# Side-by-side 64-row projections, ring places by order of reading, and three reordered steps in an attention-plus-experts kernel on eight cores

## The chip, the cores and the metric

The kernel runs on the eight cores of one Trainium2 chip. Each core computes 256 of the 2048 rows of the output and exchanges nothing with the others. The metric is the device time of one execution on the slowest core, in microseconds; three runs of the kernel before gave 277.73 to 278.64, median 278.33.

## The reference, cut to what matters

```python
xn = layernorm(x)                                # x: 1 x 2048 x 128
q, k, v = split(xn @ w_qkv.T)                    # 16 heads of 64
q = q * cos + rotate_half(q) * sin + fenc        # fenc = fourier @ w_fproj.T + b_fproj
k = k * cos + rotate_half(k) * sin + fenc
attn = softmax(q @ k.T * 64 ** -0.5)             # every row sees all 2048 keys
out = (attn @ v) @ w_out.T + b_out
# feed-forward on the same xn: gates = softmax(xn @ w_router.T), the best 2 of 8 experts,
# each with a capacity of 320 tokens; hidden = silu(xn @ w_gate.T)
y = sum_e combine[:, e] * (hidden @ w_down[e].T)
result = x + out + y
```

## The kernel before, in words

**Order.** All engines walk one list of events, `EVENTS`, each doing its own share of every event, in order; semaphores tie the shares together. `START` is a hand-written beginning; then `make_plan` lays out 64 turns. Heads go in pairs, p = 0 to 7, and pair p has the turns 8p to 8p+7. In every turn `t` the event `("S", t)` makes the scores of two key blocks of 128 keys for both heads (function `scores`), ScalarE takes their exponential, GpSimd adds it to running sums, and `("O", t)` multiplies it with the values (function `values`). The O events of two turns stand together in the even turns. Beside this, the turns of pair p prepare pair p+1 and the later value blocks.

**Precision.** A product of two float32 operands is made of three fp32r products: high times high, high times low, low times high (function `three`). So there are high and low parts of the input (`xh`, `xl`), of the weights (`wh`, `wl`, `wvh`, `wvl`), of the keys (`kh`, `kl`) and of the queries (`qh`, `ql`).

**Keys.** A chunk is 512 keys, four to a pair; chunk (p, c) lies in one of two PSUM banks `k_banks`. `kk` fills the bank: three matmuls of 128 rows by 512 columns. VectorE follows: `k_sin` (L911), the product with `cos` in place (L912), the sum with `fenc` (L917). SyncE moves `k_sin` with four transfers into `k_turn` (L427), turned by rows. One odd turn later `kf` adds `k_turn` to the bank on VectorE (L924), and ScalarE casts the result to `kh` (L738). Then `kl` on VectorE (L930) writes the low part and frees the bank: `kk` of the chunk after next waits for it (`wait_low`). The last low part of a pair, chunk 3, is placed in the pair's eighth turn, after the maxima.

**Maxima.** The exponential is taken relative to a maximum per query. `mx` events multiply 128 queries with a chunk's high keys (two matmuls of 64 rows by 512 columns, one for each head, on the two halves of the array's rows), and VectorE reduces each to a maximum (L944). After the last of a pair, VectorE makes `mwide` (L955), TensorE turns it (`mq`, two matmuls of 128 rows), ScalarE copies it (L756), and the next pair's scores need that copy.

**Values, queries.** `v` fills one ring bank with two blocks of 128 keys by 256 values: six matmuls of 128 rows by 256 columns; ScalarE copies it (L762). `qp` makes the next pair's queries and their turned form (2 x 3 matmuls of 128 rows by 256 columns) into one ring bank; VectorE multiplies them with `sin` and `cos` (L938, L939), GpSimd sums them.

**Ring.** Three PSUM banks serve `mx`, `v`, `qp`, `mq`, `fe`, `den`, `pj`, `hd`, `ct` and `ex`. The n-th event in order takes bank n modulo 3, and TensorE waits ahead of it until the event three before has been read (`wait_read`); the first of a pair of `mx` or `pj` waits for both banks.

**Turns of a head pair.** The order in turns 16 to 23, pair 2, is:

```
16: S, mx mx, O O, oc, fold, kl            20: S, mx mx, O O, kl
17: S, mx mx, kf, kk, v                    21: S, mx mx, kf, qp, qs, kk, v
18: S, mx mx, O O, den, kl                 22: S, mx mx, O O, wn, qh
19: pj pj, S, mx mx, kf, wh, wl, kk, v     23: mx mx, S, kl, v, mq, kf, ql, kk
```

`den` and `pj` are the row sums and the output projection of the pair before, `wh` and `wl` the next weights' high part (ScalarE) and low part (GpSimd, L1021). All matmuls have line L451, the helper `mm`; so the profile's rows are told apart by their tiles and shapes.

## Time and profile before

| | value |
|---|---|
| median of 3 runs | 278.33 us |
| the profiled execution | 278.31 us |
| its span (slowest core, core 0) | 276.5 us |
| spans of the other cores | 271.8 to 274.1 us |
| mean granted TensorE clock, core 0 | 0.988 |
| PE (matmul) busy | 257.0 us, 93% |
| VectorE busy | 214.7 us, 78% |
| GpSimd busy | 175.2 us, 63% |
| ScalarE busy | 138.2 us, 50% |

The span goes from the first to the last instruction on the core; the execution's time is 1.8 us longer. PE is TensorE's matmuls, PEld its weight loads, DVE is VectorE, ACT ScalarE, POOL GpSimd, SPq the queue of SyncE in which transfers are issued. A matmul's end is modelled, and successive ones overlap: the distance from start to start is what one costs.

### The profile page before, as it was taken

Reading aid. Unit: us, or ns where it says so; the run is one execution under the profiler, and the core shown is the slowest. Engines: PE = TensorE matmul, PEld = TensorE weight load, DVE = VectorE, ACT = ScalarE, POOL = GpSimd, SP = SyncE. Lnnn points to the kernel's source line nnn. Section 1 sums busy time; section 2 is a strip of 40 time slices with the busy share of each in tenths; the row PEclk is TensorE's granted clock in tenths of the full one; section 3 lists DMA queues with packets and bytes.
Section 4 is the critical chain, followed back from the end, with each engine's and each line's share of the span. In section 5 each row is a group of like instructions: output and inputs, shape, how many; then the busy total and the mean of one; then the engine's idle time right before and its main releaser. Section 6 shows DMA issues by size and latency. Waiting matters only on the chain.

```text
span 276.5 us, 6258 instructions; the slowest of 8 cores (271.8 to 276.5 us)
## 1 busy us (share of the span) xinstructions
PE 257.0 (93%) x2369; PEld 190.2 (69%) x2369; DVE 214.7 (78%) x425; ACT 138.2 (50%) x252; POOL 175.2 (63%) x118
## 2 busy tenths in 40 slices
PE   7299888899899999999999999999999999899994
PEld 7275546677578767876787678777776776577463
DVE  0778586798887898789878987898779878569472
ACT  2257557454446455545554555455556454555121
POOL 0204503468859985998599859985898677633810
PEclk9779999999999999999999999999999999999999
DMA  5996003511221121113111221122111115000000
GB/s 128 281 276 223 7 1 80 155 29 34 68 58 33 31 76 43 36 29 72 44 36 34 70 50 28 40 66 49 30 40 38 42 42 172 20 0 2 0 4 19
DMA packets 10573, 17.20 MB, mean 62 GB/s; under 512 B 2502, under 2 KB 4264, under 8 KB 10288
## 3 DMA queue, kind: packets, MB, share of 16 engines
q1 hardware_dynamic: 10544, 16.81, 23.6%
q8 instruction: 19, 0.31, 0.5%
q14 instruction: 10, 0.08, 0.1%
HBM read 9.33 MB, written 0.13 MB: 34 GB/s over the span
## 4 chain that ended last, share of the span: by engine, by line
PE 72%; DVE 15%; issue 5%; DMA 4%; ACT 2%; SPq 1%; DVEq 0%; ACTq 0%
PE ring L451 21%; PE scores_at L451 21%; PE oT L451 20%; PE k_bank L451 9%; DVE mparts L944 5%; DMA probs<-in_x 2%; DMA k_turn<-k_sin 2%; DVE k_bank L924 1%; DVE kl L930 1%; SPq L427 1%; DVE cos L837 1%; DVE probs L821 1%; DVE k_sin L911 1%; ACT v L764 1%; DVE k_bank L912 0%
## 5 line engine op out<-in xcount | busy, mean ns | idle before, releaser
L367 POOL TENSOR_TENSOR sums<-sums,probs 128x1024 f32<-128x1024 f32 x45 | 107.2, 2383 | 26.3 <-ACT probs L678 23.8
L944 DVE TENSOR_REDUCE mparts<-ring 128x1 f32<-128x512 f32 x128 | 82.2, 684 | 25.0 <-PE ring L451 24.4
L678 ACT ACTIVATE probs<-scores_at 128x1024 f32<-128x1024 f32 x64 | 66.1, 1033 | 57.4 <-PE scores_at L451 57.4
L451 PE MATMUL oT<-probs,v 128*64 128x256 f32 x512 | 62.5, 385 | 0.0
L451 PEld LDWEIGHTS oT<-probs,v 128*64 128x64 f32 x512 | 33.8, 136 | 21.0 <-issue 6.6
L451 PE MATMUL scores_at<-qh,kh 64*128 64x256 f32 x256 | 41.9, 322 | 0.8 <-ACT mq L756 0.5
L451 PE MATMUL scores_at<-qh,kl 64*128 64x256 f32 x256 | 36.4, 279 | 0.0
L451 PE MATMUL scores_at<-ql,kh 64*128 64x256 f32 x256 | 36.3, 278 | 0.0
L451 PE MATMUL scores_at<-mq,share 64*128 64x256 f32 x256 | 36.1, 277 | 0.0
L451 PEld LDWEIGHTS scores_at<-qh,kh 64*128 64x128 f32 x256 | 24.3, 184 | 14.6 <-issue 12.0
L738 ACT CAST kh<-k_bank 128x512 fp32r<-128x512 f32 x32 | 18.9, 591 | 28.1 <-DVE k_bank L924 23.5
L451 PE MATMUL ring<-kh,qh 64*128 64x512 f32 x128 | 28.7, 442 | 3.9 <-ACT logits L765 1.7
L367 POOL TENSOR_TENSOR sums<-probs 128x1024 f32<-128x1024 f32 x7 | 16.7, 2390 | 17.0 <-ACT probs L678 17.0
L451 PEld LDWEIGHTS scores_at<-ql,kh 64*128 64x128 f32 x256 | 24.4, 186 | 0.3
L451 PEld LDWEIGHTS scores_at<-mq,share 64*128 64x128 f32 x256 | 24.5, 186 | 0.0
L451 PEld LDWEIGHTS scores_at<-qh,kl 64*128 64x128 f32 x256 | 24.4, 186 | 0.0
L912 DVE TENSOR_TENSOR k_bank<-k_bank,cos 128x512 f32<-128x512 f32 x32 | 22.1, 690 | 1.6 <-PE k_bank L451 1.5
L924 DVE TENSOR_TENSOR k_bank<-k_bank,k_turn 128x512 f32<-128x512 f32 x28 | 19.4, 693 | 3.7 <-DMA k_turn<-k_sin 3.7
L911 DVE TENSOR_TENSOR k_sin<-k_bank,swapped 128x512 f32<-128x512 f32 x28 | 19.2, 684 | 3.3 <-PE k_bank L451 3.3
L917 DVE TENSOR_TENSOR k_bank<-k_bank,fenc 128x512 f32<-128x512 f32 x28 | 19.6, 700 | 1.2
L451 PEld LDWEIGHTS ring<-kh,qh 64*128 64x128 f32 x128 | 12.3, 184 | 11.7 <-DVE mparts L944 6.8
L451 PE MATMUL ring<-wvh,xh 128*128 128x256 f32 (+1 forms) x64 | 19.2, 299 | 1.0 <-DVE mparts L944 0.9
(131 smaller groups left out, 427.7 us busy)
## 6 DMA issues: line engine op xcount, KB each, us to landing
k_turn<-k_sin SPq DMA_DIRECT2D x112, 64.0 KB, 2.1
w_raw<-in_w SPq DMA_DIRECT2D x6, 192.0 KB, 2.7
probs<-in_x SPq DMA_DIRECT2D x4, 256.0 KB, 6.6
cos<-in_cos SPq DMA_DIRECT2D x4, 256.0 KB, 10.7
sin<-in_sin SPq DMA_DIRECT2D x4, 256.0 KB, 11.5
swapped<-in_swapped SPq DMA_DIRECT2D x1, 1024.0 KB, 14.8
swapped<-in_wd SPq DMA_DIRECT2D x1, 1024.0 KB, 5.0
probs<-in_four SPq DMA_DIRECT2D x4, 196.0 KB
```

The lines of the kernel that those rows point to most:

```text
L367: eng.tensor_tensor(to, to if n > 1 else old, new, ALU.add).then_inc(summed, 1)
L427: sp.dma_start(k_turns[n % 2][to:to + DH // 2, :], k_sins[n % 2][DH * h + 1 - half:DH * (h + 1):2, :])\
L451: return pe.matmul(o, l, r, start=start, stop=stop, skip_group_check=True)
L678: act.activation(probs[:, t % SLOTS, :, :, :].rearrange("p a b c -> p (a b c)"), scores_at[:, :, :].rearrange("p a b -> p (a b)"), ACT.Exp ...
L738: act.copy(kh[p % 2][:, CHUNK * c:CHUNK * (c + 1)], k_banks[n % 2][:, :]).then_inc(k_high_done, 1)
L764: act.copy(v[g % 2][:, s, :], to[:, 0:GROUP * P])
L821: ins = dve.tensor_scalar(x[:, b, :], x[:, b, :], mean_var[:, b, 0:1], stats[:, 2, b:b + 1], ALU.subtract, ALU.mult)
L911: dve.tensor_tensor(k_sins[n % 2][:, :], k, swapped[:, at], ALU.mult).then_inc(k_sined, 1)
L912: dve.tensor_tensor(k, k, cos[:, at], ALU.mult).then_inc(k_roped, 1)
L917: dve.tensor_tensor(k, k, fenc[:, at], ALU.add).then_inc(k_fenced, 1)
L924: dve.tensor_tensor(k, k, k_turns[n % 2][:, :], ALU.add).then_inc(k_summed, 1)
L944: dve.tensor_reduce(mparts[:, OWN_BLOCKS * h + i_q, c:c + 1], to[:, :], AX.X, ALU.max).then_inc(emptied["dve"], 1)
```

## The change

Four things change.

- **Side by side.** From turn 3 on, in each odd turn that has one `kk` and one `v` of the first three value groups (turns 3, 5, 7, ... 39, 19 of them), keys and values are each split along the 128 rows that are summed over. A first event `ka` takes the upper 64 rows for the keys and the lower 64 for the values, alternating matmul by matmul (2 x 3 x 2 matmuls of 64 rows by 256 columns), and a second, `kk`, takes the halves the other way round, after a wait for the first (`half_done`). `qp` of pairs 2 to 6 is split in the same way (`qa`, ahead of S, and `qr`, behind it), into two ring banks; `mq` of pairs 1 to 5 becomes `mr` and `mq`, one half each, in two ring banks, with two copies on ScalarE.
- **Order in these turns.** `kf` stands ahead of `ka` and the two `mx` (in the eighth turns it stays behind); the queries' VectorE work stands ahead of `kf`. `v` stands last.
- **The last low part.** `kl` of chunk 3 of pairs 1 to 5 moves from the eighth turn to the seventh, ahead of the last maxima.
- **Ring places.** An event takes the bank whose present holder comes first in the list, and waits for that holder's reading. Two slices of values move: `v 0 6` from turn 3 to 5, `v 0 7` from turn 5 to 7.

The turns of pair 2 become:

```
16: S, mx mx, O O, oc, fold, kl            20: S, mx mx, O O, kl
17: S, kf, ka, mx mx, kk, v                21: qa, S, qr, qp, kf, ka, mx mx, qs, kk, v
18: S, mx mx, O O, den, kl                 22: S, mx mx, O O, kl, wn, qh
19: pj pj, S, kf, ka, mx mx, wh, wl, kk, v 23: mx mx, S, ka, mr, mq, kf, ql, kk, v
```

```diff
@@ -50,7 +50,7 @@
 
 
 READER = {"xt": "act", "rk": "dve", "hd": "dve", "qp": "dve", "fe": "act", "mx": "dve", "mq": "turn",
-          "v": "act", "ct": "dve", "ex": "dve", "den": "dve", "pj": "dve"}
+          "mr": "turn", "qr": "dve", "v": "act", "ct": "dve", "ex": "dve", "den": "dve", "pj": "dve"}
 RING_SLOTS = 3
 LAST_GROUP = PAIRS // GROUP - 1
 
@@ -107,7 +107,8 @@
 MAX_AT = ((-8, 0, 0), (-7, 0, 1), (-6, 1, 0), (-5, 1, 1), (-4, 2, 0), (-3, 2, 1), (-2, 3, 0), (-1, 3, 1))
 FIRST_MAX_AT = ((-7, 0, 0), (-6, 0, 1), (-5, 1, 0), (-5, 1, 1), (-4, 2, 0), (-3, 2, 1), (-2, 3, 0), (-1, 3, 1))
 MAX_TURNED_AT = -1
-FIRST_VALUES_AT = (0, 0, 0, 1, 1, 3, 3, 5)
+FIRST_VALUES_AT = (0, 0, 0, 1, 1, 3, 5, 7)
+JOINT_FROM, JOINT_GROUPS = 3, (0, 1, 2)
 
 VALUES_AT = 1 - TURNS
 DEN_AT, PROJ_AT = TURNS + 2, TURNS + 3
@@ -127,7 +128,7 @@
         b = TURNS * p
         for c in range(CHUNKS):
             at(full, b + (WAVES_AT, FIRST_WAVES_AT)[p == 1][c], "kf", p, c)
-            if c < CHUNKS - 1:
+            if c < CHUNKS - 1 or p < PAIRS - 2:
                 at(full, b + (LEFT_AT, FIRST_LEFT_AT)[p == 1][c], "kl", p, c)
             else:
                 at(cols, b + MAX_TURNED_AT, "kl", p, c)
@@ -194,7 +195,37 @@
 
             full.get(t, []).sort(key=lambda ev: ev[0] not in ("fe", "v", "qs", "qh"))
         plan[t] = rows.get(t, []) + cols.get(t, []) + full.get(t, [])
+        if t >= JOINT_FROM and t % 2 and joint_values(full.get(t, [])):
+            plan[t] = side_by_side(t, rows[t], cols.get(t, []), full[t], early)
     return plan
+
+
+def joint_values(full):
+
+    found = [ev for ev in full if ev[0] == "v" and ev[1] in JOINT_GROUPS]
+    return found[0] if len(found) == 1 and any(ev[0] == "kk" for ev in full) else None
+
+
+def side_by_side(t, rows, cols, full, early):
+
+    values = joint_values(full)
+    keys = next(ev for ev in full if ev[0] == "kk")
+    turned = [ev for ev in full if ev[0] == "mq"]
+    queries = [ev for ev in full if ev[0] == "qp"]
+    rest = [ev for ev in full if ev[0] not in ("v", "kk", "mq", "qp")]
+    maxima = [ev for ev in rows if ev[0] == "mx" and ev not in early]
+    row = [ev for ev in rows if ev not in maxima]
+    for ev in queries:
+        at = row.index(("S", t))
+        row[at:at + 1] = [("qa", ev[1]), ("S", t), ("qr", ev[1]), ev]
+    start = ("ka", *keys[1:], *values[1:])
+    if turned:
+        row = maxima + row + cols + [start, ("mr", turned[0][1]), turned[0]]
+    else:
+        sums = [ev for ev in rest if ev[0] == "kf"]
+        rest = [ev for ev in rest if ev not in sums]
+        row = row + sums + [start] + maxima + cols
+    return row + rest + [keys, values]
 
 
 PLAN = make_plan()
@@ -217,8 +248,37 @@
 ACT_EVENTS = values_last(EVENTS)
 FILLS = [ev for ev in EVENTS if ev[0] in READER]
 FILL = {ev: n for n, ev in enumerate(FILLS)}
-RING = [ev for ev in EVENTS if in_ring(ev)]
-PLACE = {ev: n for n, ev in enumerate(RING)}
+JOINT = {ev[1:3]: ("v", *ev[3:5]) for ev in EVENTS if ev[0] == "ka"}
+HALVES = [ev for ev in EVENTS if ev[0] in ("ka", "qa")]
+HALVED = {ev[1] for ev in EVENTS if ev[0] == "qa"}
+TURNED_BY_HALVES = {ev[1] for ev in EVENTS if ev[0] == "mr"}
+
+
+def ring_order():
+
+    out = []
+    for ev in EVENTS:
+        if ev[0] == "ka":
+            out.append(JOINT[ev[1:3]])
+        elif ev[0] == "qa":
+            out += [("qp", ev[1]), ("qr", ev[1])]
+        elif in_ring(ev) and ev not in out:
+            out.append(ev)
+    return out
+
+
+def ring_places():
+
+    place, prior = {}, {}
+    held = [None] * RING_SLOTS
+    for ev in ring_order():
+        at = min(range(RING_SLOTS), key=lambda i: (-1 if held[i] is None else EVENTS.index(held[i]), i))
+        place[ev], prior[ev] = at, held[at]
+        held[at] = ev
+    return place, prior
+
+
+PLACE, PRIOR = ring_places()
 
 
 def is_full(ev):
...
@@ -502,6 +562,49 @@
                                   probs[:, t % SLOTS, h, j, :], start=(b == 0), stop=(b == BLOCKS - 1))
                 last.then_inc(values_done, 1)
 
+            def wait_place(ev):
+                if PRIOR[ev] is not None:
+                    wait_read(pe, PRIOR[ev])
+
+            def keys_and_values(p, c, first):
+
+                _, g, s = JOINT[p, c]
+                k, to = k_banks[(CHUNKS * p + c) % 2], slot(JOINT[p, c])
+                w_k, w_v = slice(P * K, P * (K + 1)), slice(GROUP * P * g, GROUP * P * (g + 1))
+                of_keys, of_values = ROWS if first else ROWS[::-1]
+                high, low = wh[p % 2], wl[p % 2]
+                for j in range(V_BLOCKS[g]):
+                    to_k, to_v = (t[:, OWN * j:OWN * (j + 1)] for t in (k, to))
+                    at = slice(CHUNK * c + OWN * j, CHUNK * c + OWN * (j + 1))
+                    b = slice(P * (V_BLOCKS[g] * s + j), P * (V_BLOCKS[g] * s + j + 1))
+                    for n, (w, x_k, x_v, u) in enumerate(((high, xh, xh, wvh), (high, xl, xh, wvl), (low, xh, xl, wvh))):
+                        start, stop = first and n == 0 and j == 0, not first and n == 2
+                        if first:
+                            mm(to_k, w[of_keys, w_k], x_k[of_keys, at], start, stop)
+                        last_v = mm(to_v, x_v[of_values, b], u[of_values, w_v], start, stop)
+                        if first:
+                            last = last_v
+                        else:
+                            last_k = mm(to_k, w[of_keys, w_k], x_k[of_keys, at], start, stop)
+                if first:
+                    last.then_inc(half_done, 1)
+                else:
+                    last_v.then_inc(filled, 1)
+                    last_k.then_inc(k_filled, 1)
+
+            def query_halves(p, first):
+
+                to, to_turned = slot(("qp", p)), slot(("qr", p))
+                upper, lower = ((to, Q), (to_turned, RQ)) if first else ((to_turned, RQ), (to, Q))
+                high, low = wh[p % 2], wl[p % 2]
+                for n, (w, part) in enumerate(((high, xh), (high, xl), (low, xh))):
+                    for row, (o, f) in zip(ROWS, (upper, lower)):
+                        last = mm(o[:, 0:OWN], w[row, P * f:P * (f + 1)], part[row, 0:OWN], first and n == 0, not first and n == 2)
+                        if not first and n == 2:
+                            last.then_inc(filled, 1)
+                if first:
+                    last.then_inc(half_done, 1)
+
             def waves(to, at):
                 return mm(to, wf[0:FROWS, :], four[0:FROWS, at], start=False, stop=False)
 
@@ -516,11 +619,9 @@
             def fill(ev):
                 kind, to = ev[0], slot(ev)
                 if in_ring(ev):
-                    i = PLACE[ev]
-                    if (kind == "mx" and ev[4] == 0 or kind == "pj" and ev[2] == 0) and i + 1 >= RING_SLOTS:
-                        wait_read(pe, RING[i + 1 - RING_SLOTS])
-                    if i >= RING_SLOTS:
-                        wait_read(pe, RING[i - RING_SLOTS])
+                    if (kind == "mx" and ev[4] == 0 or kind == "pj" and ev[2] == 0):
+                        wait_place((*ev[:-1], 1))
+                    wait_place(ev)
                 if ev == ("xt", 0):
                     pe.wait_ge(consts_set, 1)
                 for _ in range(WARM.get(ev, 0)):
@@ -630,8 +731,47 @@
                 elif kind == "O":
                     values(ev[1])
                 elif kind == "dn":
-                    wait_read(pe, RING[PLACE[("den", PAIRS - 1)] - RING_SLOTS])
+                    wait_place(("den", PAIRS - 1))
                     folded_sums(PAIRS - 1, slot(("den", PAIRS - 1)), False)
+                elif kind == "ka":
+                    _, p, c, g, s = ev
+                    n = CHUNKS * p + c
+                    wait_place(("v", g, s))
+                    if c == 0:
+                        pe.wait_ge(wl_done, p + 1)
+                    wait_low(pe, n - 2)
+                    if g == 0:
+                        pe.wait_ge(wvl_done, 1)
+                        wait_read(pe, ("xt", s // 2))
+                    keys_and_values(p, c, True)
+                elif kind == "kk" and ev[1:] in JOINT:
+                    pe.wait_ge(half_done, 1 + HALVES.index(("ka", *ev[1:], *JOINT[ev[1:]][1:])))
+                    keys_and_values(ev[1], ev[2], False)
+                elif kind == "v" and ev in JOINT.values():
+                    continue
+                elif kind == "qa":
+                    wait_place(("qp", ev[1]))
+                    wait_place(("qr", ev[1]))
+                    pe.wait_ge(wl_done, ev[1] + 1)
+                    query_halves(ev[1], True)
+                elif kind == "qr":
+                    pe.wait_ge(half_done, 1 + HALVES.index(("qa", ev[1])))
+                    query_halves(ev[1], False)
+                elif kind == "qp" and ev[1] in HALVED:
+                    continue
+                elif kind == "mr":
+                    p = ev[1]
+                    wait_place(ev)
+                    wait_place(("mq", p))
+                    pe.wait_ge(mwide_ready, p + 1)
+                    for i_q in range(OWN_BLOCKS):
+                        at = slice(DH * i_q, DH * (i_q + 1))
+                        for row, to in zip(ROWS, (slot(ev), slot(("mq", p)))):
+                            last = mm(to[:, at], mwide[row, i_q, :, :].rearrange("p h r -> p (h r)"), minus[row, row])
+                            if i_q == OWN_BLOCKS - 1:
+                                last.then_inc(filled, 1)
+                elif kind == "mq" and ev[1] in TURNED_BY_HALVES:
+                    continue
                 elif kind in READER:
                     fill(ev)
                 elif kind == "xl" and ev[1]:
@@ -749,6 +889,12 @@
                     if p >= QSETS:
                         act.wait_ge(scores_done, TURNS * (p - QSETS + 1))
                     act.copy(qh[p % QSETS][:, :], q_sum[:, :]).then_inc(q_high_done, 1)
+                elif kind == "mr" or kind == "mq" and ev[1] in TURNED_BY_HALVES:
+                    p, h = ev[1], kind == "mq"
+                    if p >= 2:
+                        act.wait_ge(scores_done, TURNS * (p - 1))
+                    of_half = mq[p % 2][:, :].rearrange("p (i q) -> p i q", i=OWN_BLOCKS)[:, :, DH * h:DH * (h + 1)]
+                    act.copy(of_half, to[:, 0:P].rearrange("p (i q) -> p i q", i=OWN_BLOCKS)).then_inc(emptied["turn"], 1)
                 elif kind == "mq":
                     p = ev[1]
                     if p >= 2:
@@ -928,6 +1074,11 @@
                     at = slice(CHUNK * c, CHUNK * (c + 1))
                     dve.wait_ge(k_high_done, n + 1)
                     dve.tensor_tensor(kl[p % 2][:, at], k_banks[n % 2][:, :], kh[p % 2][:, at].bitcast(F32), ALU.subtract).then_inc(k_rest_done, 1)
+                elif kind == "qr":
+                    dve.wait_ge(q_low_done, ev[1])
+                    dve.tensor_tensor(q_turn[:, :], to[:, 0:OWN], sin[:, 0:OWN], ALU.mult).then_inc(emptied["dve"], 1)
+                elif kind == "qp" and ev[1] in HALVED:
+                    dve.tensor_tensor(q_sum[:, :], to[:, 0:OWN], cos[:, 0:OWN], ALU.mult).then_inc(emptied["dve"], 1)
                 elif kind == "qp":
                     p = ev[1]
                     if p:
```

## Rows read from the trace of the kernel before

**Rows 1.** Stretches: window, its us, busy PE, PEld, DVE, ACT, POOL, clock, DMA, GB/s

```profile
101.51:129.32 27.81, 27.62 (x277) 20.91 (x276) 23.95 (x41) 14.80 (x25) 22.40 (x15) 1.00 0.20 47
```

**Rows 2.** Timeline of TensorE, turns 17 to 19: start, length, engine, line, operation, tiles

```profile
104.77 0.38 PE L451 MATMUL scores_at<-qh,kh 64*128 64x256 f32 x2
...
105.82 0.40 PE L451 MATMUL ring<-kh,qh 64*128 64x512 f32 x2
...
106.14 0.50 PE L451 MATMUL k_bank<-xh,wh 128*128 128x512 f32 x1
...
107.73 0.39 PE L451 MATMUL scores_at<-qh,kh 64*128 64x256 f32 x2
...
107.96 0.28 PE L451 MATMUL scores_at<-ql,kh 64*128 64x256 f32 x2
108.08 0.28 PE L451 MATMUL scores_at<-qh,kl 64*128 64x256 f32 x2
...
109.34 1.95 PE L451 MATMUL oT<-probs,v 128*64 128x256 f32 x16
...
111.63 0.71 PE L451 MATMUL ring<-wo,o_raw 64*128 64x128 f32 x8
...
112.10 0.37 PE L451 MATMUL scores_at<-qh,kh 64*128 64x256 f32 x2
```

**Rows 3.** Timeline of ScalarE and VectorE in the same stretch

```profile
106.02 1.03 ACT L678 ACTIVATE probs<-scores_at 128x1024 f32<-128x1024 f32 x1 [0.77 <-PE scores_at L451]
...
106.25 1.29 DVE L944 TENSOR_REDUCE mparts<-ring 128x1 f32<-128x512 f32 x2 [0.81 <-PE ring L451]
...
107.46 0.69 DVE L924 TENSOR_TENSOR k_bank<-k_bank,k_turn 128x512 f32<-128x512 f32 x1
...
108.05 0.68 DVE L911 TENSOR_TENSOR k_sin<-k_bank,swapped 128x512 f32<-128x512 f32 x1
...
109.98 1.28 DVE L944 TENSOR_REDUCE mparts<-ring 128x1 f32<-128x512 f32 x2
...
111.97 0.69 DVE L930 TENSOR_TENSOR kl<-k_bank,kh 128x512 fp32r<-128x512 f32 x1
```

**Rows 4.** Timeline of TensorE, GpSimd and VectorE, turns 20 to 24

```profile
116.67 1.95 PE L451 MATMUL oT<-probs,v 128*64 128x256 f32 x16
...
117.02 1.00 POOL L1021 TENSOR_TENSOR wl<-w_raw,wh 128x384 fp32r<-128x384 f32 x1
...
118.55 0.39 PE L451 MATMUL scores_at<-qh,kh 64*128 64x256 f32 x2
...
122.05 0.41 DVE L938 TENSOR_TENSOR q_turn<-ring,sin 128x256 f32<-128x256 f32 x1
...
124.64 2.68 DVE L944 TENSOR_REDUCE mparts<-ring 128x1 f32<-128x512 f32 x4
...
127.35 0.42 DVE L955 TENSOR_TENSOR mwide<-mlead,mparts 128x256 fp32r<-128x256 f32 x1
...
127.69 0.68 DVE L930 TENSOR_TENSOR kl<-k_bank,kh 128x512 fp32r<-128x512 f32 x1
...
129.32 0.39 PE L451 MATMUL scores_at<-qh,kh 64*128 64x256 f32 x2
```

**Rows 5.** The `k_turn` transfers of two chunks: forms and first and last start, then issue to landing

```profile
L427 SPq DMA_DIRECT2D k_turn<-k_sin x4: 467/596/1245, 102.3 to 104.8; - x4
DMA to landing us min/median/max: 2.1/2.5/2.8
...
L427 SPq DMA_DIRECT2D k_turn<-k_sin x4: 462/594/595, 108.8 to 110.5; - x4
DMA to landing us min/median/max: 2.0/2.1/2.1
```

**Rows 6.** Timeline of TensorE, first score matmuls of turns 3 and 8

```profile
55.69 0.28 PE L451 MATMUL scores_at<-qh,kh 64*128 64x256 f32 x2
...
73.70 0.39 PE L451 MATMUL scores_at<-qh,kh 64*128 64x256 f32 x2
```

More of the change, by code:

```diff
@@ L314, in block_kernel @@
         wh_done, wl_done, wvh_done, wvl_done = sem("wh_done"), sem("wl_done"), sem("wvh_done"), sem("wvl_done")
-        filled = sem("ring_filled")
+        filled, half_done = sem("ring_filled"), sem("half_done")
         emptied = {"low": sem("ring_read_low"), "dve": sem("ring_read_dve"), "act": sem("ring_read_act"), "turn": sem("ring_read_turn")}
@@ L330, in slot @@
         def slot(ev):
-            return scores_at[:, ev[1] % 2, :] if ev[0] == "xt" else ring[PLACE[ev] % RING_SLOTS]
+            return scores_at[:, ev[1] % 2, :] if ev[0] == "xt" else ring[PLACE[ev]]
         def wait_low(eng, n):
```

## The prediction

> **What bounds the kernel now.** I read the busy shares first, then the stretches, then the timeline of one head pair, engine by engine. A head pair takes 27.81 us, and in it matmuls are busy 27.62 us, VectorE 23.95, GpSimd 22.40 [rows 1]. The four pairs of turns 8 to 39 have this same length, so what is found for one counts four times. TensorE's idle share looks like nothing, but its busy time holds stalls and mode changes: a score pair (two matmuls of 64 rows by 256 columns) follows the next at 0.12 us, while the first pair after a 128-row matmul stands 0.23 us before its successor [rows 2]. So each change between 64 and 128 rows costs 0.11 us there, and about 0.09 us more at the last matmul before it. VectorE has 3.9 us free per pair, and it is in order: whether TensorE's gain arrives depends on where these 3.9 us lie.
>
> **The change part by part, in us.** One head pair is worked out, with zero at the first score matmul of its first turn. Unit costs: score turn 8 x 0.118 = 0.95, and 1.05 if it follows another mode [rows 2]; two maxima 0.24 on TensorE, 0.33 with a mode change behind; O 1.88 (116.67 to 118.55) [rows 4]; from a maximum's matmul to its reduction 0.43 (105.82 to 106.25); two reductions 1.21, `kf` 0.59, the three key operations 1.93 (108.05 to 109.98) [rows 2, 3]; `kl` 0.6, as the others on 512 columns.
>
> Side by side, no row shows it. It replaces 3 matmuls of 512 and 6 of 256 columns by 24 of 64 rows and 256 columns. The nearest row is the score pair: 12 pairs x 0.118 = 1.42, against 1.59 measured for keys and values with the change of mode behind them (106.14 to 107.73) [rows 2]. Bounds: 1.39, the 1.59 without its 0.2 of mode changes, and 12 x 0.236 = 2.83 if the two of a pair did not overlap. I take 1.42, since scores have the same shape and also alternate between two banks. An odd turn then lasts 1.05 + 0.71 (`ka`) + 0.24 + 0.71 (`kk`) = 2.71 against 2.96, and the even turn behind it loses another 0.1: 0.36 per odd turn, and over 19 of them 6.8 us, if TensorE alone decided.
>
> It does not. In the changed turn VectorE has to do `kf`, two reductions, then `k_sin`, `cos`, `fenc`, then the even turn's two reductions and `kl`, and each link hangs on the other engine:
>
> - Turn 16: S at 0, O at 1.28, turn 17 at 3.16 (3.26 before). `k_sin` at 0.05, reductions 1.96 to 3.17, `kl` to 3.77.
> - Turn 17: `kf` now comes before the maxima, and needs `k_turn`. On time, a chunk's last transfer lands 4.6 after `k_sin` starts (108.05, last issue 110.5, 2.1 to landing) [rows 3, 5], so `kf` starts at 4.71. `ka` runs 4.21 to 4.92, the maxima's matmuls follow, their reductions run 5.35 to 6.55, `k_sin` from 6.55. S of turn 18 at 5.87.
> - Turn 18: the next reductions start only at 6.55 + 1.93 = 8.49. `pj` needs both of their ring banks, read by 9.78, where it could have gone at 9.44 (2.29 behind O, 109.34 to 111.63); with 0.1 for the signal and 0.47 for `pj` [rows 2] turn 19 starts at 10.35.
> - Turn 19: S 1.03, `ka` 0.71, 0.43 to the reduction: 12.53. `kf` before it is free (landed 11.15). `k_sin` at 13.73. Turn 20 at 13.04.
> - Turn 20 and 21: reductions at 15.67; `qa` needs the first one's bank, so 16.45 instead of 16.2; S at 16.91, `qr` behind it, VectorE's two query products (0.41 each, overlapping) [rows 4] from 18.41, where VectorE has been idle since 17.47. The maxima take the banks of the queries, so they wait for both products: 19.25. GpSimd's `wl` (117.02 to 118.02) [rows 4], needed by `qa`, follows `pj` and comes out at 16.3: no cost, but only 0.1 of cover. From there VectorE is never idle: `kf`, two reductions, `k_sin` at 21.05, turn 22's two, `kl`, turn 23's two, `mwide` at 26.1.
> - Turn 23: before, `mwide` came 2.7 behind the first of four reductions, `kl` behind it, and the last `kk` waited for that `kl` [rows 4]. That wait is gone, but `kl` now stands in front of `mwide` and delays it by 0.6. From `mwide` to turn 24 it was 1.97 (127.35 to 129.32) [rows 4]; without the wait and with the two halves and two copies I take 1.6 (bounds 1.46, TensorE alone, and 1.97). Turn 24 starts at 27.7.
>
> So a pair takes 27.70 where it took 27.81. TensorE now has 2.5 us of stalls in it, in front of `pj`, `qa`, the maxima of turns 21 and 23, and `mr`. Four pairs give 0.44, and 0.1 in turn 40.
>
> Pair 0 differs: turn 3 had two slices of values (12 matmuls, 1.4) and now has one beside the keys, so turn 4 can start 1.2 earlier; by the same working VectorE's chain eats 0.45 of it until turn 8, which started 18.01 us behind turn 3 [rows 6]. Gain 0.75. All on-time gains: 1.3 us.
>
> Against it stands what `kf`'s new place exposes. Landings are not all on time: one chunk's first issue is at 102.3, its last at 104.8, landing 106.9, 4.6 behind the first issue; another's are 108.8, 110.5 and 112.6, 3.8 behind [rows 5]. Before, two reductions stood ahead of `kf` and hid the 0.7. Now, in turn 17 and its kind, it falls on the chain in full; in the other odd turns the first 0.7 is still hidden. Read in this way, nine of the 24 chunks of pairs 2 to 7 land late, up to 1.3; the two shown are the two kinds. With one in three late in four such turns (4 x 0.375 x 0.85 = 1.3) and some 0.5 from the other twelve, the cost is 1.8 (bounds 0 and 4 x 1.3 = 5.2). Other costs, at nothing: ring waits other than those named end before their turn; the issues of the four transfers keep their order; transfers of weights are unmoved; the instruction count of TensorE rises by about 300 matmuls, hidden as they are issued beside running ones.
>
> Sum against the profiled execution, 278.31 (276.5 of span and 1.8 around it; 0.02 from the median): - 1.3 + 1.8 = + 0.5, so 278.8.
>
> A rule speaks against the change. The score rows show two weight loads and two matmuls each 0.12 us [rows 2]. The Trainium skill, "TensorE: Matmul & The Clock Gate", section "LDWEIGHTS (loading the stationary operand)", has a weight load take the number of columns over 1.2 GHz, whatever the rows: an estimate of 107 ns for each of 24 loads, where there were 9. By that alone, with loads one behind the other, a joint turn would need 2.56 us instead of 1.42, and the kernel about 300 us. The same page, in "The mechanism" of row and column tiling, lets loads overlap when their row groups differ, as they do here; the trace agrees with that, at 0.12 us a pair.
>
> **The rivals.** *B, TensorE's gain passes through.* For it: 93% of matmul time against 78% for VectorE, 3.9 us free on VectorE per pair. Against it: my schedule finds this free time used by waits for TensorE and transfers. Full effect 16 x 0.36 + 0.8 = 6.6 us, 271.7; half of it, 275, is this case's likeliest. *C, slower by exposed transfers.* The mechanism is `kf` ahead of the maxima: from a mean lateness of about 0.35 per odd turn on, the cost exceeds the gain. If the first odd turn of each pair is always late by 0.85 and two of the others by 0.4, it is 4 x 1.65 = 6.6, less 1.3: 283.6; with half of that lateness beyond A's 1.8, 281.2. For it: the new order leaves 0 us of slack in turn 17. Against: most landings are on time. *D, pairs do not overlap* in the new use (keys and values share no operand, unlike scores, where both come from the same tiles): 19 x 1.4 = 27 us, 305. The rows speak against it. *E, the change does not do what it says:* the drain of modes stays because `O` still changes it in even turns; that is counted.
>
> **How the numbers follow.** A measurement of this kernel tells 0.3%, 0.83 us, from no change. Forecast A, coupled engines, 278.8 with its own range 277.3 to 280.3: 0.60, of which faster 0.05, same 0.36, slower 0.19. B 0.27, all faster. C 0.11 and D 0.02, slower. That gives 0.32, 0.36 and 0.32. The range 275.0 to 281.0 leaves out about half of B's full effect, the worse half of C, and D.
>
> **What would show it.** Right: score pitch 0.12 in `ka`; a pair of 27.5 to 28.3 us with VectorE still about 23.9 busy; TensorE idle in front of `pj`, `qa` and `mr`; VectorE waiting for `k_turn` at L924 many times, where it is now hardly ever. Wrong: a pair under 27 us (B), or a joint turn's `ka` over 0.8 us (D); a forecast of late landings is wrong if L924's waits for transfers sum to more than 6 or less than 2 us beyond turn 17's built-in one.

## The result and the profile after

Over 14 runs each on the same chips the changed kernel takes 280.94 us (279.19 to 282.96) and the kernel before 278.49 (277.73 to 279.57); the ratio is 1.0083, with a 95% interval of 1.0055 to 1.0112. Now and then an execution of either kernel falls into a slower state with a lower clock on some cores; ratios and intervals, here and below, leave those out. So the change makes the kernel slower by 2.3 us. The median lies in the stated range, 275.0 to 281.0, but by 0.06 us only, and six of the 14 runs lie above it: that it lies inside is luck. The likeliest case had 0.5 us and a range of its own up to 280.3, which the result left on the slow side. The profiled execution of the changed kernel took 279.19 us, the fastest of its 14.

The page of the changed kernel has these rows: the span, the busy times, and the shares of the chain that ended last (the work followed back from the last instruction, at each step to what released it), by engine and by line. The last row is that chain's in the kernel before.

```profile
span 277.4 us, 6931 instructions; the slowest of 8 cores (273.6 to 277.4 us)
PE 251.0 (90%) x2694; PEld 191.9 (69%) x2694; DVE 213.5 (77%) x425; ACT 138.8 (50%) x257; POOL 175.4 (63%) x118
...
PE 41%; DVE 33%; DMA 9%; issue 8%; SPq 6%; ACT 2%; DVEq 0%; ACTq 0%
PE ring L511 15%; DVE mparts L1095 14%; PE scores_at L511 11%; PE oT L511 10%; DMA k_turn<-k_sin 7%; SPq L487 6%; PE k_bank L511 5%; DVE k_sin L1057 4%; DVE k_bank L1070 3%; DVE k_bank L1058 3%; DMA probs<-in_x 2%; DVE k_bank L1063 2%; DVE mwide L1106 1%; DVE cos L983 1%; ACT v L910 1%
...
PE 72%; DVE 15%; issue 5%; DMA 4%; ACT 2%; SPq 1%; DVEq 0%; ACTq 0%
```

TensorE is busy for 6 us less than before. Its share of the chain fell from 72% to 41%; VectorE's rose from 15% to 33%, that of transfers from 4% to 9%, that of SyncE's queue from 1% to 6%. The work became lighter on the engine that is busiest, and the chain left that engine.

The four head pairs of turns 8 to 39 as stretches (the window, its length, busy PE, PEld, DVE, ACT and POOL, clock, share of transfers, GB/s), to be held against the 27.81 us of [rows 1]:

```profile
70.63:100.23 29.60, 26.80 (x349) 21.43 (x346) 23.91 (x41) 14.85 (x26) 23.08 (x16) 1.00 0.20 47
100.23:129.41 29.18, 26.56 (x349) 21.37 (x346) 23.93 (x41) 14.94 (x26) 22.40 (x15) 1.00 0.19 44
129.41:158.09 28.68, 26.60 (x349) 21.41 (x346) 23.95 (x41) 14.96 (x26) 22.44 (x15) 1.00 0.19 46
158.09:185.94 27.85, 26.31 (x349) 21.32 (x346) 24.03 (x41) 15.05 (x26) 22.42 (x15) 1.00 0.20 47
```

In the kernel before, the four were equal on the profiled core. Now they are 29.60, 29.18, 28.68 and 27.85, while PE's busy time fell from 27.62 to 26.3 to 26.8 and VectorE's stayed at 23.9 to 24.0. The last pair is what the changed order costs when nothing is late. The question is what the other three have in addition.

The waits of the changed kernel (us in total, times, longest), and the last row from the kernel before:

```profile
PEld ring L511 <- DVE mparts L1095: 19.8, 29, 1.3
...
DVE k_bank L1070 <- DMA k_turn<-k_sin: 14.2, 12, 2.3
...
PE ring L511 <- DVE mparts L1095: 7.9, 18, 1.1
...
PE ring L511 <- DVE mwide L1106: 3.8, 6, 0.7
...
DVE k_bank L924 <- DMA k_turn<-k_sin: 3.7, 2, 2.0
```

L1070 is `kf`. It waited for `k_turn` 12 times and 14.2 us in all, 10.9 of them in turns 8 to 39; in the kernel before that row, with `kf` on L924, was 3.7 us, in two waits, both before turn 8.

Turns 16 to 19 of the slow second pair, on its timeline (start, length, engine, line, operation, tiles, and in brackets the idle time ahead and what ended it), with `kf`'s transfers below:

```profile
100.46 0.69 DVE L1057 TENSOR_TENSOR k_sin<-k_bank,swapped 128x512 f32<-128x512 f32 x1 [0.78 <-PE k_bank L511]
...
103.42 0.38 PE L511 MATMUL scores_at<-qh,kh 64*128 64x256 f32 x2
...
104.47 0.31 PE L511 MATMUL k_bank<-xh,wh 64*128 64x256 f32 x1
...
105.21 0.42 PE L511 MATMUL ring<-kh,qh 64*128 64x512 f32 x2
...
106.27 0.29 PE L511 MATMUL scores_at<-qh,kh 64*128 64x256 f32 x2
...
106.50 0.70 DVE L1070 TENSOR_TENSOR k_bank<-k_bank,k_turn 128x512 f32<-128x512 f32 x1 [2.22 <-DMA k_turn<-k_sin]
...
107.11 1.28 DVE L1095 TENSOR_REDUCE mparts<-ring 128x1 f32<-128x512 f32 x2
...
107.23 0.58 ACT L878 CAST kh<-k_bank 128x512 fp32r<-128x512 f32 x1 [1.53 <-DVE k_bank L1070]
...
108.44 0.50 PE L511 MATMUL ring<-kh,qh 64*128 64x512 f32 x2 [1.06 <-DVE mparts L1095]
...
110.23 1.28 DVE L1095 TENSOR_REDUCE mparts<-ring 128x1 f32<-128x512 f32 x2
...
111.56 0.72 PE L511 MATMUL ring<-wo,o_raw 64*128 64x128 f32 x8 [0.33 <-DVE mparts L1095]
...
112.03 0.36 PE L511 MATMUL scores_at<-qh,kh 64*128 64x256 f32 x2
```

```profile
L487 SPq DMA_DIRECT2D k_turn<-k_sin x4: 467/594/1922, 101.2 to 104.3; - x4
DMA to landing us min/median/max: 2.1/2.6/3.5
```

`k_sin` of this chunk starts at 100.46. The first of its four transfers is issued at 101.2 and the last at 104.3, one issue having taken 1.92 us instead of 0.6, and the last lands 2.1 later, at 106.4: the late kind of [rows 5], and worse. `kf` starts at 106.50 after 2.22 us of idle VectorE. By then TensorE has done `ka`, both maxima (105.21) and `kk`, and has begun the scores of turn 18 (106.27). But the reductions, queued behind `kf`, run only at 107.11, so the ring banks come free late: the maxima of turn 18 wait 1.06 us to 108.44, O behind them, `pj` waits again for the reductions of 110.23, and turn 19 starts at 112.03. Turn 18 is 5.77 us long. In [rows 2] it was 4.37, and in the undisturbed pair of this kernel it is 4.43.

### The profile page after: what moved, and what is told of

The parts are those of the page before. It is cut to its first block, busy times and chain, and to the rows that moved or that the text cites. A ratio compares the mean times of both kernels' runs of the same rounds, so it can differ in the third digit from the quotient of the medians.

```text
span 277.4 us, 6931 instructions; the slowest of 8 cores (273.6 to 277.4 us)
## 1 busy us (share of the span) xinstructions
PE 251.0 (90%) x2694; PEld 191.9 (69%) x2694; DVE 213.5 (77%) x425; ACT 138.8 (50%) x257; POOL 175.4 (63%) x118
## 4 chain that ended last, share of the span: by engine, by line
PE 41%; DVE 33%; DMA 9%; issue 8%; SPq 6%; ACT 2%; DVEq 0%; ACTq 0%
PE ring L511 15%; DVE mparts L1095 14%; PE scores_at L511 11%; PE oT L511 10%; DMA k_turn<-k_sin 7%; SPq L487 6%; PE k_bank L511 5%; DVE k_sin L1057 4%; DVE k_bank L1070 3%; DVE k_bank L1058 3%; DMA probs<-in_x 2%; DVE k_bank L1063 2%; DVE mwide L1106 1%; DVE cos L983 1%; ACT v L910 1%
## 5 line engine op out<-in xcount | busy, mean ns | idle before, releaser
L511 PE MATMUL scores_at<-qh,kh 64*128 64x256 f32 x256 | 40.1, 303 | 0.8 <-issue 0.5
L511 PE MATMUL scores_at<-mq,share 64*128 64x256 f32 x256 | 36.9, 278 | 0.0
L511 PE MATMUL ring<-wvh,xh 64*128 64x256 f32 (+2 forms) x102 | 31.0, 304 | 0.9 <-DVE mparts L1095 0.9
L511 PEld LDWEIGHTS scores_at<-qh,kh 64*128 64x128 f32 x256 | 25.0, 185 | 8.6 <-issue 7.5
L511 PE MATMUL k_bank<-xh,wh 64*128 64x256 f32 (+1 forms) x89 | 28.9, 325 | 1.6 <-DVE xl L1037 1.5
L1070 DVE TENSOR_TENSOR k_bank<-k_bank,k_turn 128x512 f32<-128x512 f32 x28 | 19.5, 695 | 14.2 <-DMA k_turn<-k_sin 14.2
L878 ACT CAST kh<-k_bank 128x512 fp32r<-128x512 f32 x32 | 19.0, 593 | 20.8 <-DVE k_bank L1070 16.1
L511 PE MATMUL ring<-wvh,xl 64*128 64x256 f32 (+2 forms) x102 | 28.4, 278 | 0.0
L511 PE MATMUL ring<-wvl,xh 64*128 64x256 f32 (+2 forms) x102 | 28.3, 278 | 0.0
L511 PE MATMUL k_bank<-xl,wh 64*128 64x256 f32 (+1 forms) x89 | 26.5, 297 | 0.0
L511 PE MATMUL k_bank<-xh,wl 64*128 64x256 f32 (+1 forms) x89 | 26.4, 296 | 0.0
L511 PEld LDWEIGHTS scores_at<-ql,kh 64*128 64x128 f32 x256 | 25.1, 186 | 0.3
```

The source lines that it names most:

```text
L511: return pe.matmul(o, l, r, start=start, stop=stop, skip_group_check=True)
L878: act.copy(kh[p % 2][:, CHUNK * c:CHUNK * (c + 1)], k_banks[n % 2][:, :]).then_inc(k_high_done, 1)
L1070: dve.tensor_tensor(k, k, k_turns[n % 2][:, :], ALU.add).then_inc(k_summed, 1)
```

## The experiments

Each was timed beside the kernel before on its own chip; ratios are to that, with the 95% interval in brackets. "Pair" is the distance between first score matmuls eight turns apart. Over the eight cores, the pairs of turns 8 to 39 lie between 27.80 and 28.47 in the kernel before, median 27.82, and between 27.78 and 29.60 in the changed one, median 28.44. A pair is called undisturbed where no landing was late in it.

**e1 and e2: the transfers taken away, after and before.** The edit in both, with the waits for `turn_here` at the two places on VectorE:

```diff
-                if kind == "kk" and ev[1]:
-                    ...
-                            sp.dma_start(k_turns[n % 2][to:to + DH // 2, :], k_sins[n % 2][...])\
-                              .then_inc(turn_here[n % 2], 16)
```

> The changed kernel without the four k_turn transfers of each chunk of pairs 1 to 7 and without the waits for them: kf adds whatever k_turn held, so the keys are wrong from pair 1 on. Theory (late landings, exposed because kf now stands ahead of the maxima, make the change slow): the pairs of turns 8 to 31, 29.60, 29.18 and 28.68 us in the changed kernel, all fall to the 27.85 of its undisturbed fourth pair; L1070 waits for nothing. The total is about 275.5, of which some 2.5 come from turns 1 and 2, where transfers were waited for before too. Rival (two ring banks instead of three, or the split matmuls, cost by themselves): the pairs stay above 28.5.

> The kernel before without the same transfers and waits; keys wrong from pair 1 on. Theory: pairs stay 27.81, since every late landing was hidden; the total falls only by what turns 1 and 2 waited, to about 276, that is 0.5 above the changed kernel without transfers. Rival (TensorE's gain is real and only lateness hides it): the changed kernel without transfers is 4 us or more faster than this one.

Measured: e1 0.9927 (0.9896 to 0.9958), 277.35 us; e2 0.9967 (0.9931 to 1.0004), 278.41 us. The stretches of the four pairs of e1, and the first two of e2:

```profile
73.70:101.44 27.74, 26.32 (x349) 21.34 (x346) 23.85 (x41) 15.08 (x26) 23.14 (x16) 1.00 0.03 9
101.44:129.17 27.73, 26.32 (x348) 21.34 (x346) 23.85 (x41) 15.07 (x26) 22.44 (x15) 1.00 0.03 9
129.17:156.90 27.73, 26.32 (x348) 21.34 (x346) 23.85 (x41) 15.07 (x26) 22.44 (x15) 1.00 0.03 9
156.90:184.64 27.74, 26.33 (x349) 21.34 (x346) 23.85 (x41) 15.08 (x26) 22.45 (x15) 1.00 0.03 9
```

```profile
73.79:101.59 27.80, 27.63 (x277) 20.95 (x277) 23.93 (x41) 14.68 (x25) 23.05 (x16) 1.00 0.03 9
101.59:129.40 27.81, 27.62 (x277) 20.90 (x276) 23.93 (x41) 14.80 (x25) 22.40 (x15) 1.00 0.03 9
```

All of e1's pairs are 27.73 or 27.74, on every core within 27.72 to 27.76. The unevenness of the changed kernel is gone with the transfers, and the same removal did nothing to these pairs of the kernel before (27.80 and 27.81). It did little there altogether: on five of its eight cores the last pair is 28.15 to 28.47 with the transfers, because `kf` of turn 31 waits for a late landing (0.97 us on core 4), and this goes too; from turn 8 to turn 40 the median core loses 111.64 - 111.26 = 0.38 us to lateness. The landings on time are gone from e1 as well, but they cost little: the last pair of the changed kernel, with all its transfers, is 27.78 to 27.87 on seven of the eight cores. So the loss is late landings, and the rival that split matmuls or ring banks cost by themselves falls. The other rival falls too: without any lateness TensorE's lighter work is worth 0.08 us per pair, not 1.4. The expected totals were 1.9 and 2.4 us too low, since turns 1 and 2 were held up by more than transfers: in the kernel before, turn 1 went from 5.39 to 5.17 us only and turn 2 from 4.81 to 4.03, and on most cores turn 2 was at 4.02 already.

**e3: maxima ahead again, in all odd turns without queries.**

```diff
-        row = row + sums + [start] + maxima + cols
+        if queries:
+            row = row + sums + [start] + maxima + cols
+        else:
+            row = row + maxima + sums + [start] + cols
```

> The changed kernel, but in odd turns without queries the order is S, mx mx, kf, ka, kk, as before for VectorE (maxima ahead of kf), so kk follows ka directly and waits for its last matmul (0.3). Theory: late landings are hidden again except in the query turns; an on-time pair is 28.1 because of the half_done wait and the later high keys, but every pair has it; total about 279.0. Rival (the order of kf and maxima is not what costs): total 281 to 282, with pairs still uneven.

Measured: 1.0133 (1.0091 to 1.0175), 282.89 us. The total missed the expectation by almost 4 us. Pairs did become more even (median 28.57, the lowest 28.31), but at a higher level than the 28.1 expected. Turn by turn, in its undisturbed pairs, the first odd turn and the even one behind it cost only 0.17 us more than in e1 together (3.03 + 4.29 against 2.84 + 4.31), while the second odd turn costs 3.31 against 2.78, of which the even turn behind it gives back 0.13 (3.61 against 3.74). That split decided the later experiments: the order is cheap in one odd turn and dear in the other.

**e4: kf behind the maxima, ka still ahead of them.**

```diff
-        row = row + sums + [start] + maxima + cols
+        row = row + [start] + maxima + sums + cols
```

> The changed kernel, but kf behind the two maxima of the odd turns, with ka still ahead of them: S, ka, mx mx, kf, kk. Theory: landings are hidden, but kf no longer fits into VectorE's gap and the high keys come about 1.2 us later than the even turn's maxima want them; pairs about 29.3, all alike, total about 283. Rival (undoing the order simply undoes the loss): pairs below 28, total 278 or less.

Measured: 1.0381 (1.0326 to 1.0435), 290.22 us; pairs 30.33, alike. The direction was expected, its size was not: 2.6 us per pair above e1 instead of 1.6. The timeline of the first odd turn and the next:

```profile
110.08 1.29 DVE L1095 TENSOR_REDUCE mparts<-ring 128x1 f32<-128x512 f32 x2 [1.36 <-PE ring L511]
...
111.29 0.69 DVE L1070 TENSOR_TENSOR k_bank<-k_bank,k_turn 128x512 f32<-128x512 f32 x1
...
112.01 0.59 ACT L878 CAST kh<-k_bank 128x512 fp32r<-128x512 f32 x1 [1.86 <-DVE k_bank L1070]
...
112.74 0.50 PE L511 MATMUL ring<-kh,qh 64*128 64x512 f32 x2 [0.92 <-ACT kh L878]
```

The reductions of the maxima start at 110.08, because `ka` stands ahead of their matmuls, `kf` follows at 111.29, the high keys are cast at 112.01, and the maxima of the next turn wait 0.92 us for them. So `kf` ahead of the maxima is not a mistake in itself: with `ka` in front it is the only early place for it.

**e5, e6, e7: where side by side pays.** e5 leaves the turns with queries as they were before, e6 also puts the maxima first in the first odd turn of a pair, e7 also leaves the eighth turns, with `kl` behind `mwide`, as they were.

```diff
-        if t >= JOINT_FROM and t % 2 and joint_values(full.get(t, [])):
+        if t >= JOINT_FROM and t % 2 and joint_values(full.get(t, [])) and not any(ev[0] == "qp" for ev in full[t]):
...
+        if t % TURNS == 1:                                      # e6 and e7
+            row = row + maxima + sums + [start] + cols
```

```diff
-... and not any(ev[0] == "qp" for ev in full[t]):
+... and t % TURNS in (1, 3):                                    # e7
...
-            if c < CHUNKS - 1 or p < PAIRS - 2:
+            if c < CHUNKS - 1:
```

> The changed kernel with the query turns (5, 13, 21, 29, 37) left as they were before: S, mx mx, kf, qp in one bank with 128 rows, kk, v. Theory (on VectorE the split queries open a gap of 0.9 us ahead of its chain of the turns 21 to 23): an on-time pair falls from 27.73 to 27.0, and late landings still cost what they do in turns 17 and 19; total about 277.8. Rival (TensorE's own work sets the pair, which is 0.36 more with this turn's mode changes back): pairs rise to 28.1, total 282.

> As e5, and in the first odd turn of each pair (9, 17, 25, 33) the maxima stand ahead of kf and ka; the other odd turns as changed. Theory: there the gap in which VectorE waits for the landing is as long as the one in which it waits for the maxima, so the order costs only 0.2 us and hides a late landing whole: pairs 27.2, all alike, total about 275.8, below the kernel before. Rival (the half_done wait costs more than the lateness): no better than e5.

> As e6, but the eighth turns too are as before: kl of chunk 3 behind mwide, mq whole, keys and values with 128 rows. So only two of four odd turns are side by side. Theory: mwide comes 0.6 earlier because kl no longer stands in front of it, and from mwide to the next score it is 1.97 instead of 1.6: pairs 0.1 to 0.25 shorter than in e6, total about 275.2. Rival (the more turns side by side the better): 0.4 per pair longer than e6, 277.4.

Measured: e5 0.9932 (0.9905 to 0.9959), 277.15 us; e6 0.9873 (0.9836 to 0.9910), 275.29; e7 0.9888 (0.9848 to 0.9928), 275.77. e5 and e6 came out within 0.7 us of what was expected; undisturbed pairs are 27.11 in e5 and 27.22 in e6. A part of what they gain on the changed kernel lies in pair 0: turns 3 to 7 take 16.63 and 16.69 us on the median core, where the changed kernel takes 17.40. e6 is the best kernel of this study, 3.5 us below the kernel before by the ratio and with runs that spread over 0.6 us only. e7 does not differ from e6 (undisturbed pair 27.27), so both its reasons are not borne out: in e6's undisturbed pairs turn 23 already lasts 3.48 us, and 3.50 in the kernel before. The pairs of e6 on its slowest core, then its turns 17 and 18, and in the last row `kf` of turn 29:

```profile
72.04:99.27 27.23, 26.51 (x328) 21.19 (x325) 23.94 (x41) 14.84 (x26) 23.22 (x16) 1.00 0.22 51
99.27:126.75 27.48, 26.64 (x327) 21.24 (x325) 24.02 (x41) 14.81 (x26) 22.49 (x15) 1.00 0.20 47
126.75:154.67 27.92, 26.93 (x328) 21.36 (x325) 24.03 (x41) 14.77 (x26) 22.48 (x15) 1.00 0.21 47
154.67:181.97 27.30, 26.49 (x327) 21.16 (x325) 24.03 (x41) 14.85 (x26) 22.31 (x15) 1.00 0.21 47
```

```profile
102.47 0.38 PE L514 MATMUL scores_at<-qh,kh 64*128 64x256 f32 x2
...
103.52 0.39 PE L514 MATMUL ring<-kh,qh 64*128 64x512 f32 x2
...
103.94 1.29 DVE L1098 TENSOR_REDUCE mparts<-ring 128x1 f32<-128x512 f32 x2 [0.63 <-PE ring L514]
...
105.15 0.69 DVE L1073 TENSOR_TENSOR k_bank<-k_bank,k_turn 128x512 f32<-128x512 f32 x1
...
105.49 0.28 PE L514 MATMUL scores_at<-qh,kh 64*128 64x256 f32 x2
...
105.87 0.59 ACT L881 CAST kh<-k_bank 128x512 fp32r<-128x512 f32 x1 [1.12 <-DVE k_bank L1073]
...
106.60 0.49 PE L514 MATMUL ring<-kh,qh 64*128 64x512 f32 x2
...
146.78 0.70 DVE L1073 TENSOR_TENSOR k_bank<-k_bank,k_turn 128x512 f32<-128x512 f32 x1 [0.60 <-DMA k_turn<-k_sin]
```

Here the matmuls of the maxima start at 103.52 and the reductions at 103.94. `kf` at 105.15 begins without a wait, and the next maxima's matmuls start at 106.60, only about 0.16 us behind the end of the scores, held by the high keys cast from 105.87 on. In the timeline of the changed kernel above, the same gap of VectorE (from `kl` to the reductions) was spent waiting for a landing; here it is spent waiting for the maxima, and what lands late, lands during the reductions. The uneven rest (27.48 and 27.92) comes from turns 21 to 23 and 29 to 31. There `kf` stands behind the maxima as in the kernel before, yet waits for `k_turn`, 0.60 us in turn 29: the expectation that all pairs are alike did not hold, and why these landings are no longer hidden was not tested.

**e8: ring places in turn.**

```diff
-        at = min(range(RING_SLOTS), key=lambda i: (-1 if held[i] is None else EVENTS.index(held[i]), i))
+        at = len(place) % RING_SLOTS
```

> The changed kernel with the ring places in turn, modulo 3, instead of by order of reading. Theory: on-time pairs stay 27.7 to 27.9; after a late landing the even turn's maxima wait for one reduction of the odd turn instead of two, so each late landing costs up to 0.6 less; total about 280.0. Rival (the new ring places are what costs): pairs all fall below 27.8 and the total to 278.

Measured: 1.0133 (1.0090 to 1.0177), 282.44 us, not better than the changed kernel; both theory and rival had it faster. Its shortest pair is 27.92 and turn 18 behind a late landing still lasts 5.2 us:

```profile
107.74 0.70 DVE L1070 TENSOR_TENSOR k_bank<-k_bank,k_turn 128x512 f32<-128x512 f32 x1 [1.69 <-DMA k_turn<-k_sin]
...
108.35 1.28 DVE L1095 TENSOR_REDUCE mparts<-ring 128x1 f32<-128x512 f32 x2
...
108.48 0.59 ACT L878 CAST kh<-k_bank 128x512 fp32r<-128x512 f32 x1 [0.95 <-DVE k_bank L1070]
108.96 0.59 ACT L908 COPY v<-ring 128x512 f32<-128x512 f32 x1
...
109.65 0.50 PE L511 MATMUL ring<-kh,qh 64*128 64x512 f32 x2 [0.47 <-DVE mparts L1095]
```

With places in turn, the next maxima wait for the bank of `v`, and ScalarE copies that (L908, to 109.55) only after it has cast the high keys (L878, from 108.48), which in turn needs the late `kf` of 107.74. One wait took the place of the other. The brackets name VectorE, though the first reduction, which had the other bank, was over at about 109.03; what ended the wait was, by the order of ring places, the copy.

**e9 and e10: two parts of the change alone, on the kernel before.**

```diff
+        if t >= 3 and t % 2 and t < TURNS * (PAIRS - 3) + 1 and t % TURNS != TURNS - 1:      # e9
+            sums = [ev for ev in plan[t] if ev[0] == "kf"]
+            plan[t] = [ev for ev in plan[t] if ev not in sums]
+            at = plan[t].index(("S", t)) + 1
+            plan[t][at:at] = sums
...
-            if c < CHUNKS - 1:                                                               # e10
+            if c < CHUNKS - 1 or p < PAIRS - 2:
```

> The kernel before with one part of the change alone: in turns 3 to 37 that are odd and not the eighth of a pair, kf stands ahead of the two maxima. No split matmuls, old ring places. Theory: on time, kf fits into the gap in which VectorE waits for the maxima, and pairs stay 27.8; a late landing in the first odd turn now costs 0.3 to 1.0, so the total rises by about 1 us, to 280.0 against 279.0. Rival (late landings cost only where TensorE has become quicker): no change, within 0.3 us.

> The kernel before with another part alone: kl of chunk 3 of pairs 1 to 5 in the seventh turn, ahead of the last maxima. Theory: kk in the eighth turn no longer waits for it, but mwide comes 0.6 later, and the pair gets 0.2 to 0.3 longer: total 1.2 us more. Rival (the wait was the bound): pairs 0.3 shorter, total 1.3 less.

Measured: e9 1.0129 (1.0085 to 1.0173), 282.47 us; e10 0.9989 (0.9960 to 1.0018), 278.79 us. The four pairs of e9, and its wait for the transfers:

```profile
75.33:104.51 29.18, 27.80 (x277) 20.70 (x277) 23.85 (x41) 14.73 (x25) 23.11 (x16) 1.00 0.19 47
104.51:132.79 28.28, 27.54 (x277) 20.79 (x276) 23.86 (x41) 14.87 (x25) 22.37 (x15) 1.00 0.19 46
132.79:160.26 27.47, 27.30 (x277) 20.64 (x277) 23.95 (x41) 15.03 (x25) 22.38 (x15) 1.00 0.20 47
160.26:187.63 27.37, 27.20 (x278) 20.74 (x277) 23.99 (x41) 14.96 (x25) 22.37 (x15) 1.00 0.19 47
```

```profile
DVE k_bank L929 <- DMA k_turn<-k_sin: 16.6, 15, 2.0
```

`kf` in front of the maxima, alone and with the old matmuls, costs at least as much as the whole change, with 16.6 us of waits for landings. The loss lies elsewhere, though: on the median core turns 3 to 7 take 20.07 us instead of 18.03, with a wait of 1.9 us for a landing in turn 5, and the four pairs together only 0.5 more. In the query turns e9 also leaves `kf` ahead of the queries' VectorE work, where the change puts it behind. So e9 shows that this order alone exposes landings; how much of the change's own loss is due to it, it does not show. It also shows what the order is good for, which was not expected: the undisturbed last pair is 27.37, 0.44 shorter than before, since the high keys come earlier and TensorE no longer waits for them in the even turns (turns 18 and 20 at 4.14 and 3.25 us, against 4.37 and 3.47). So the order has a gain of 0.44 us where landings are on time, and a loss where they are late. e10 costs 0.09 us per pair and nothing that the total shows; I had expected 0.25.

**e11 and e12: the one place.** e11 is the changed kernel with `if t % TURNS == 1: row = row + maxima + sums + [start] + cols` and nothing else; e12 is the changed kernel itself on the same chip.

> The changed kernel with one edit: in the first odd turn of each pair (9, 17, 25, 33) the two maxima stand ahead of kf and ka. Theory: this is where all slack against late landings was lost, so the pairs become even at 27.9 (27.73 and the 0.2 of the later order, plus late landings of the query turns), and the total falls by 2 to 3 us against the changed kernel of the same call, to about that of the kernel before. Rival (lateness in the other odd turns matters as much): less than 1 us gained.

> The changed kernel unaltered, on the same chip as e11 for comparison: 1.008 of the kernel before, pairs between 27.85 and 29.6, unevenly, by where the late landings fall.

Measured: e11 1.0011 (0.9977 to 1.0044), e12 1.0085 (1.0054 to 1.0115). The one edit, in four turns out of 64, takes back 2.1 us by the ratios, and leaves no loss that is clear of the noise. From turn 8 to turn 40 the median core takes 112.55 us in e11, 113.73 in e12, 111.64 in the kernel before; so the traces, of one execution each, show a little more than half of that stretch's loss taken back. Pairs are not all even at 27.9 (27.90 to 29.43, median 28.11): the other odd turns are hit too, though more seldom, so that part of the expectation holds only roughly.

## Why the prediction was right or wrong, point by point

- **Changes of mode and the price of the split matmuls: right in the main.** In the timeline above `ka` goes from 104.47 to 105.21, 0.74 against the 0.71 taken. `kk`, behind a wait for the first half, takes 0.82 (105.45 to 106.27), so both together take 1.56 against 1.42, and turn 17 lasts 2.84 against 2.71 predicted and 2.97 before: half of the forecast gain of that turn came. Rival D falls: it had 2.83. The rule on the time of a weight load (the Trainium skill, "TensorE: Matmul & The Clock Gate", "LDWEIGHTS (loading the stationary operand)"), taken with loads one behind the other, would have made it 2.56; the trace, with 24 loads and matmuls in 1.56 us, shows that they overlap.
- **TensorE's gain does not pass: right, and the closest part.** The hand schedule gave 27.70 for a pair with every landing on time; e1 has 27.73. Its turns 17 to 21 and 24 started at 3.16, 5.87, 10.35, 13.04, 16.91 and 27.70; in e1 they start at 3.19, 6.03, 10.34, 13.13, 16.87 and 27.73. Turn by turn the schedule was off by up to 0.17, now too long, now too short, so an agreement within 0.03 is in part luck. From `mwide` to the next score I took 1.6; it is 1.58. Rival B falls for this kernel. The first four turns of a pair do gain, 13.13 against 13.58, and the last four lose, 14.60 against 14.24. e5 shows that the loss hangs on the query turns: with these as they were before, a pair is 0.6 us shorter than in e1. Whether it is the split of the queries, their two ring banks or the order there, no run tells apart.
- **Pair 0: right in size.** Turns 3 to 8 take 17.40 us on the median core against 18.03 before, 0.63 gained for 0.75 forecast. On-time gains altogether, e1 against e2 on the median core: 0.65 + 0.32 = 0.97 for 1.3.
- **Late landings: the failed term.** The place, the first odd turn of a pair, was right, as e11 shows, and so was the price of each, its lateness in full. The term that was mis-sized is the number of late landings there: 3 in 8, or 1.5 in four such turns, at 0.85 each, 1.3 us in all. In the profiled core three of the four were late: turns 10, 18 and 26 are 1.53, 1.46 and 0.91 above the 4.31 of e1, together 3.9. Over all cores 19 of 32 were late, by 0.96 us in the mean, and the other 13 cost 0.10 each: 2.4 us per core. From turn 8 to turn 40 the median core loses 113.70 - 110.94 = 2.76 us in all, against 1.8.
- **Why the number was wrong.** I had taken a share over all chunks for four particular ones. Call a chunk late when its last landing comes over 4.9 us behind the start of `k_sin`. Over all cores and the chunks of pairs 2 to 7 the share did not rise: 74 of 192 before, 58 of 192 after. But the same chunks are late on most cores, and those which the change exposes were among them: the one that `kf` of turn 17 adds was late on seven cores, that of turn 25 on all eight, that of turn 9 on four, that of turn 33 on none. In the kernel before these four were late 14 times in 32, so its trace could give the new number only roughly.
- **The sum.** From turn 3 to turn 40 the median core takes 131.10 us, against 129.67 before: 1.4 us more, where the sum had 0.5. The measured 2.3 us is a little more; the rest is not placed. It is not that the slowest core suffers more than the others. The cores do differ from turn 8 to turn 40, by 111.96 to 115.31 us after and 111.25 to 111.92 before. But over the runs the slowest core's span is 2.9 us above the median core's in the changed kernel (3.4 in e12), and 2.9 to 3.4 in the kernel before on the chips of the experiments. Much of that comes from the beginning: the first score matmul stands at 37.6 to 41.8 us on the eight cores before, and at 37.4 to 41.5 after.
- **Case A against case C.** Both are one mechanism at two sizes, and I drew the line between them by the wrong size. The measured median, 280.94, lies next to C's 281.2, which had 0.11; the 0.32 for "slower" was too low for what the working said of slack zero in turn 17.
- **"L924's waits sum to more than 6 or less than 2 us":** of the 14.2 us, 3.3 lie before turn 8 and 3.6 are the built-in wait of 0.9 in each of four turns; 7.3 are left, and the mark for a wrong forecast of landings is reached. Some 2 us of these are waits of 0.65 in turns 19, 27 and 35, which cost nothing. Of the marks for the right part, `pj` waits (0.33 us at 111.56), `mr` and `mq` wait (3.8 us for `mwide`), and VectorE is still 23.9 busy; for `qa` no wait for a reduction shows.

## What to carry to other kernels

When an engine that is 93% busy is made lighter, work out by hand one period of the chain through the other in-order engines first: here it said that almost nothing would arrive, 0.11 us per pair, and 0.08 did. An instruction that waits for a transfer must not stand ahead of work that is ready and on which another engine's buffers hang; where it stands in front of idle time anyway, let the ready work take that time. And where a change exposes the lateness of transfers, read it for the very transfers that are exposed, on all cores, and not as a share over all of them, and keep a margin, since the late ones are partly others in the new kernel: here 74 and 58 of 192 were late in the two kernels, but 14 and then 19 of the 32 exposed ones.

## What the runs showed of the hardware that was not expected

- The time from a chunk's `k_sin` to its last landing is mostly of two kinds, about 4.55 to 4.6 us, and 4.9 to 6.5. The late kind has either one issue of 0.9 to 2.0 us in place of 0.6 or slower landings of single transfers (up to 3.9 us in place of 2.1), and it hits the same chunks on most cores of a run, partly others in another kernel. What it is was not tested and stays open.
- Two matmuls of 64 rows on the two halves of the array keep 0.12 us a pair also when they share no operand and write to two different banks: the six pairs of keys and values in `ka` take 0.74 us (104.47 to 105.21), the pitch that two heads' scores have in [rows 2].
